# Negated scores under a minimum, a tile's rows turned later, and projections accumulated in pairs

**Profiler page.** One profiled execution on the slowest core, in us unless ns is written; L12 is line 12 of the kernel. 1 busy time (PEld: TensorE's weight loads), 2 busy tenths in 40 slices (PEclk: granted clock), 3 DMA queues, 4 the chain that ended last, 5 costly groups with the idle time before them and its releaser, 6 DMA issues.

```text
span 983.1 us, 17674 instructions
## 1 busy us (share of the span) xinstructions
PE 852.5 (87%) x5718; PEld 560.0 (57%) x5719; DVE 638.3 (65%) x1774; ACT 526.9 (54%) x1287; POOL 313.5 (32%) x478
## 2 busy tenths in 40 slices
PE   7888899999969988898888988889876558999996
PEld 3775775666746655555555555555543327446665
DVE  1644636455456679988889889898987764622225
ACT  2313113222256678897888978889886772122220
POOL 2312100000567745444454444544531001200004
PEclk9879979999989999999999999999995557899998
DMA  9100000113400000000000000000008301011112
GB/s 355 65 1 1 1 1 1 43 43 125 209 1 1 1 2 1 2 2 1 2 1 2 2 1 2 1 2 2 1 2 362 152 22 44 27 43 43 43 49 91
DMA packets 14846, 42.94 MB, mean 44 GB/s; under 512 B 2608, under 2 KB 9776, under 8 KB 13616
## 3 DMA queue, kind: packets, MB, share of 16 engines
q1 hardware_dynamic: 13440, 38.22, 10.3%
q0 software_dynamic: 768, 2.10, 0.7%
q10 hardware_dynamic: 560, 1.64, 0.5%
HBM read 35.92 MB, written 6.03 MB: 43 GB/s over the span
## 4 chain that ended last, share of the span: by engine, by line
PE 54%; ACT 17%; DVE 15%; issue 11%; POOL 2%; DMA 1%; DVEq 0%; ACTq 0%; POOLq 0%; SPq 0%
PE psum L1362 19%; ACT probs_zone L755 7%; PE psum L1184 5%; ACT early L800 5%; PE psum L626 4%; ACT early L807 4%; PE psum L1139 3%; PE psum L685 3%; PE psum L634 3%; PE psum L1194 3%; DVE early L967 2%; PE psum L651 2%; PE psum L436 1%; DVE probs_zone L871 1%; PE psum L609 1%
## 5 line engine op out<-in xcount | busy, mean ns | idle before, releaser
L961 DVE TENSOR_REDUCE mx_t<-psum 128x1 f32<-128x1024 f32 x128 | 156.1, 1220 | 33.7 <-PE psum L685 32.4
L800 ACT ACTIVATE early<-psum,nb_t,sq_all 128x1024 uint8<-128x1024 f32 x128 | 153.9, 1203 | 2.1 <-POOL nb_t L1058 1.7
L755 ACT ACTIVATE probs_zone<-probs_zone,region 128x128 f32<-128x128 f32 x256 | 99.2, 391 | 10.6 <-DVE region L877 10.6
L609 PE MATMUL psum<-region,XT 128*128 128x384 f32 x256 | 98.9, 510 | 1.2 <-DVE region L852 1.2
L1058 POOL TENSOR_SCALAR nb_t<-mx_t,nsq_all 128x1 f32<-128x1 f32 x128 | 33.9, 265 | 193.5 <-DVE mx_t L961 190.5
L685 PE MATMUL psum<-kspT,early 64*128 64x512 bf16 x256 | 56.2, 429 | 44.8 <-DVE early L967 28.1
L967 DVE CAST early<-psum 128x512 f16<-128x512 uint8 x128 | 87.1, 681 | 2.3 <-PE psum L693 2.2
L807 ACT ACTIVATE early<-psum 128x512 f16<-128x512 uint8 x128 | 75.2, 587 | 20.2 <-PE psum L693 20.2
L1362 PE MATMUL psum<-early,region 128*128 128x256 f32 (+4 forms) x464 | 76.5, 356 | 5.0 <-DVE region L1773 3.4
L1362 PE MATMUL psum<-XT,early 128*128 128x512 f32 (+1 forms) x152 | 71.8, 631 | 6.2 <-DMA XT<-in_xT 5.3
L1362 PEld LDWEIGHTS psum<-early,region 128*128 128x128 f32 (+3 forms) x464 | 66.0, 197 | 16.8 <-issue 6.1
(11 more groups left out here) (255 smaller groups left out, 1648.0 us busy)
## 6 DMA issues: line engine op xcount, KB each, us to landing
early<-in_fc SPq DMA_DIRECT2D x16, 256.0 KB, 2.8
region<-in_w_dn SPq DMA_DIRECT2D x1, 4096.0 KB, 32.7
region<-in_w_qkv SPq DMA_DIRECT2D x1, 3072.0 KB, 11.7
region<-in_WoT SPq DMA_DIRECT2D x1, 2048.0 KB, 19.4
early<-x_slots SPq DMA_DIRECT2D x16, 128.0 KB, 2.2
x_slots<-H SPq DMA_DIRECT2D x1, 1920.0 KB, 19.4
y_slots<-early SPq DMA_DIRECT2D x15, 128.0 KB, 1.7
region<-in_b_qkv SPq DMA_DIRECT2D x1, 1536.0 KB, 14.9
```

What stands on the lines that cost most here:

```text
L609: ins = pe.matmul(psum[:, B_ROWS, 0:QKV], XT[:, k, b * P:b * P + P], w_qkv[:, h, k, :], start=(k == 0), stop=(k == KD - 1))
L755: act.activation(sl, sl, ACT.Exp, bias=m_t[:, s % 2, g:g + 1], accum_out=d_t[:, s % 2, g:g + 1]).then_inc(exps_done, 1)
L800: act.activation(c_t[:, g % 2, :], scores_at(g), ACT.Exp, bias=nb_t[:, g % 2:g % 2 + 1], scale=sq_all[:, b, h:h + 1], accum_out=sums_t[:, ...
L961: dve.tensor_reduce(mx_t[:, g % 2:g % 2 + 1], scores_at(g), AX, ALU.max).then_inc(maxed, 1)
```

**Timings so far.**

| What | Before |
| --- | --- |
| median of 3 runs (lowest to highest) | 985.23 us (982.79 to 989.76) |
| the profiled execution: its own time, and its span | 984.91 us, 983.1 us |
| mean granted clock of TensorE | 0.92 |
| busy over the span: TensorE, VectorE, ScalarE, GpSimd | 87%, 65%, 54%, 32% |
| 300 to 330 us (grouped-only): TensorE, VectorE, ScalarE busy | 29.20, 19.89, 19.70 us of 30 |
| 540 to 570 us (merged): TensorE, VectorE, ScalarE busy | 27.84, 27.31, 27.68 us of 30 |
| 570 to 600 us (merged): TensorE, VectorE, ScalarE busy | 25.29, 26.10, 23.38 us of 30 |
| granted clock, 540 to 570 us and 570 to 600 us | 1.00, 0.94 |

**Computes.**

```
scores = einsum('bkgsd,bktd->bkgst', qg, k) * SCALE      # qg: 8 key heads x group of 4
scores = where(causal, scores * key_weights, -inf)
a = softmax(scores, axis=-1)
o = einsum('bkgst,bktd->bkgsd', a, v)                    # -> [tokens, 32 heads * 64]
x = layernorm(x + o @ Wo.T + bo)
```

**Change tried.** Three edits. VectorE's reduction now writes the negated masked scores and takes their minimum, which is the negative of the maximum; the separate negation is gone, and the exponential multiplies its input by -1. In the merged part, `turn_x` and `copy_x` move behind the transposition and the copy of the probabilities of the same iteration. The projection of an even step is left for the odd step after it, where four matmuls accumulate both steps in one bank, and VectorE adds one sum for two steps; `oT1` gets a fourth buffer, and the buffers behind it move.

```
 project(s), TensorE
-    hh = s % KV
+    if not last_of_pair(s):          # s % 2 == 1
+        return
+    hh = s % KV - 1
     pe.wait_ge(values_copied, s + 1)
-    claim(y_bank(s), y_read, s + 1)
-    for j in range(2):
-        ins = pe.matmul(psum[:, y_bank(s), 0:D], oT1[:, s % 3, j * P:j * P + P], WoT1[:, 2 * hh + j, :],
-                        start=(j == 0), stop=(j == 1))
+    claim(y_bank(s), y_read, s // 2 + 1)
+    for n in range(2):
+        for j in range(2):
+            ins = pe.matmul(psum[:, y_bank(s), 0:D], oT1[:, (s - 1 + n) % 4, j * P:j * P + P], WoT1[:, 2 * (hh + n) + j, :],
+                            start=(n == j == 0), stop=(n == j == 1))
 merged part, TensorE's order
     at_head(i, 1, 0, weighted_values)
-    at_tile(i, 5, turn_x)
     at_step(i, 1, turn_rows)
     at_step(i, 3, project)
     at_head(i, 0, 1, head_scores)
     at_head(i, 1, 1, weighted_values)
     at_tile(i, 6, queries)
     at_step(i, 1, scores)
     at_step(i, 2, turn_probs)
+    at_tile(i, 5, turn_x)
     at_head(i, 0, 0, turn_counts)
 merged part, ScalarE's order
     at_head(i, 1, 1, unpack_first)
-    at_tile(i, 5, copy_x)
     at_step(i, 1, copy_rows)
     at_head(i, 0, 0, count_probs)
     at_step(i, 2, copy_probs)
+    at_tile(i, 5, copy_x)
     at_head(i, 0, 0, unpack_first)
 exp_of(s, g), ScalarE
-    act.wait_ge(neg_max, s + 1)
-    act.activation(sl, sl, ACT.Exp, bias=m_t[:, s % 2, g:g + 1], accum_out=...)
+    act.wait_ge(s_read, s + 1)
+    act.activation(sl, sl, ACT.Exp, bias=m_t[:, s % 2, g:g + 1], scale=-1.0, accum_out=...)
 masked_max -> masked_negated, VectorE
-    causal1, 1.0, -3e38, ALU.add, ALU.max, m_t[:, s % 2, g:g + 1])
+    causal1, -1.0, 3e38, ALU.add, ALU.min, m_t[:, s % 2, g:g + 1])
-def negative(s):
-    dve.wait_ge(s_read, s + 1)
-    dve.tensor_scalar(m_t[:, s % 2, :], m_t[:, s % 2, :], -1.0, None, ALU.mult).then_inc(neg_max, 1)
 add_projected(s), VectorE
+    if not last_of_pair(s):
+        return
-    dve.wait_ge(y_full, s + 1)
+    dve.wait_ge(y_full, s // 2 + 1)
```

More of the change, by code:

```diff
@@ L285, in build @@
         q_rows = early[:, 512 + 2 * N:512 + 2 * N + D].rearrange("p (h c) -> p h c", h=HX)
-        oT1 = early[:, 768 + 2 * N:768 + 2 * N + 6 * P].rearrange("p (r n) -> p r n", r=3)
+        oT1 = early[:, 768 + 2 * N:768 + 2 * N + 8 * P].rearrange("p (r n) -> p r n", r=4)
         am = sb("am", [P, 2 * HX])
@@ L298, in build @@
         PAIRED = NB // 2
-        rT_t = early[:, 3584:3584 + N].bitcast(F16).rearrange("p (r c i t) -> p r c i t", r=2, c=PAIRED, i=2)
-        c_t = early[:, 3584 + N:3584 + N + N // 2].bitcast(U8).rearrange("p (r n) -> p r n", r=2)
+        rT_t = early[:, 3840:3840 + N].bitcast(F16).rearrange("p (r c i t) -> p r c i t", r=2, c=PAIRED, i=2)
+        c_t = early[:, 3840 + N:3840 + N + N // 2].bitcast(U8).rearrange("p (r n) -> p r n", r=2)
         I2 = 512
@@ L537, in build @@
         raw_ready, straight_ready, crossed_ready, rope_done = sem("raw_ready"), sem("straight_ready"), sem("crossed_ready"), sem("rope_done")
-        qk_turned, s_full, s_read, neg_max = sem("qk_turned"), sem("s_full"), sem("s_read"), sem("neg_max")
+        qk_turned, s_full, s_read = sem("qk_turned"), sem("s_full"), sem("s_read")
         exps_done, recip_ready, probs_ready = sem("exps_done"), sem("recip_ready"), sem("probs_ready")
@@ L556, in y_bank, with last_of_pair @@
             return 2 if s < E_BEHIND - 4 else B_ROWS
+        def last_of_pair(s):
+            return s % 2 == 1
         def steps_in_order():
@@ L753, in exp_of @@
                 sl = S1[:, s % 2, g * P:g * P + P]
-                act.wait_ge(neg_max, s + 1)
-                act.activation(sl, sl, ACT.Exp, bias=m_t[:, s % 2, g:g + 1], accum_out=d_t[:, s % 2, g:g + 1]).then_inc(exps_done, 1)
+                act.wait_ge(s_read, s + 1)
+                act.activation(sl, sl, ACT.Exp, bias=m_t[:, s % 2, g:g + 1], scale=-1.0, accum_out=d_t[:, s % 2, g:g + 1]).then_inc(exps_done, 1)
             def exp_first(s):
@@ L775, in copy_values @@
                 act.wait_ge(o_full, s + 1)
-                if s >= 3:
-                    act.wait_ge(y_full, s - 2)
-                act.activation(oT1[:, s % 3, :], psum[:, values_bank(s), 0:2 * P], ACT.Copy).then_inc(values_copied, 1)
+                if s >= 4:
+                    act.wait_ge(y_full, s // 2 - 1)
+                act.activation(oT1[:, s % 4, :], psum[:, values_bank(s), 0:2 * P], ACT.Copy).then_inc(values_copied, 1)
             def copy_x(b):
@@ L861, in straight_rows, with masked_negated @@
                                   cos1.unsqueeze(1).to_broadcast([P, GRP + 1, 2, DH // 2]), ALU.mult).then_inc(straight_ready, 1)
-            def masked_max(s):
+            def masked_negated(s):
                 dve.wait_ge(s_full, s + 1)
@@ L885, in add_projected @@
             def add_projected(s):
-                b, hh = s // KV, s % KV
-                dve.wait_ge(y_full, s + 1)
+                if not last_of_pair(s):
+                    return
+                b, hh = s // KV, s % KV - 1
+                dve.wait_ge(y_full, s // 2 + 1)
                 if hh:
-                    dve.wait_ge(y_read, s)
+                    dve.wait_ge(y_read, s // 2)
                 else:
@@ L901, in tile_stats @@
             def tile_stats(b):
-                dve.wait_ge(y_read, KV * (b + 1))
+                dve.wait_ge(y_read, KV // 2 * (b + 1))
                 dve.bn_stats(st[:, b, :], H[:, b, :]).then_inc(query_step, 1)
@@ L993, in merged_dve @@
                 at_tile(i, 7, query_units)
-                at_step(i, 1, masked_max)
+                at_step(i, 1, masked_negated)
                 at_tile(i, 6, query_max)
-                at_step(i, 1, negative)
                 at_tile(i, 6, query_unit)
@@ L1001, in merged_dve @@
             for i in range(E_BEHIND, ITERATIONS):
-                at_step(i, 2, negative)
                 at_tile(i, 5, tile_normalise)
@@ L1960, in _ @@
             sp.dma_start(WoT1, W["WoT1"]).then_inc(s_w["WoT1"], 16)
-            sp.wait_ge(y_full, C_STEPS)
+            sp.wait_ge(y_full, C_STEPS // 2)
             sp.dma_start(W_gu, W["w_gu"]).then_inc(s_w["w_gu"], 16)
```

**Outcome.** The edit cost 1.8% of the run time.

| What | Before | After |
| --- | --- | --- |
| median (lowest to highest) | 987.12 us (982.79 to 989.76), 4 runs | 1001.99 us (997.76 to 1006.52), 4 runs |
| the profiled execution: its own time, and its span | 984.91 us, 983.1 us | 1000.97 us, 999.2 us |
| mean granted clock of TensorE | 0.92 | 0.909 |
| busy: TensorE, VectorE, ScalarE | 852.5, 638.3, 526.9 us | 861.3, 610.2, 528.3 us |

The changed kernel takes 1.0175 times as long, interval 1.0134 to 1.0217. The two medians above alone give 1.015; against 984.25 us, the median of 25 later executions of the kernel before, 1001.99 us is 1.018. VectorE has 28 us less to do and the kernel is 15 to 18 us slower. TensorE executes the same 5,718 matmul records and is busy 9 us longer.

The account below looks back on a forecast made before the run. The prediction took a ring of waits through ScalarE and TensorE, not VectorE, to bound the kernel. Late turn 18 us, negation and saved additions 6, less 12 for the pairing: 12 us less, 973 us (960 to 986 in 8 of 10 cases).

Parts of the forecast that it names:

- 18 us of gain for the late turn: Merged part: turning a tile's rows at the iteration's end saves about 2.7 us in each of seven turning iterations, 18 us.
- 12 us of loss for the pairing: Merged part: projecting two steps together in the odd one costs 0.55 us in each of 21 odd steps, 12 us.
- An even step gives nothing back: Merged part: an even step freed of its projection gains nothing, since its cycle of waits does not run through the projection.
- An odd step loses 0.55 us: Merged part: the odd step's projection lasts 1.03 us more, finds 0.46 us idle, and lengthens the cycle by about 0.55 us.
- In the grouped-only part the dropped negation gains 2 us: Grouped-only part: exponentials waited 10.6 us in all for the negation, mostly here; with TensorE nearly always busy, 2 us gained.
- Negation and saved additions give 4 us in the merged part: Merged part: dropped negation and fewer VectorE additions, which pay mostly in two iterations a tile, together gain 4 us.
- The strongest way to the other side: Doubled projection costs its full 1.03 us in all 32 odd steps: 33 us against 24 us gained, ending at 994 us.

**Why the prediction was wrong.**

It forecast 973 us (960 to 986); the kernel took 1001.99, against 987.12 before. The main cause is the pairing: with a projection for every step again the kernel takes 981.85 us (0.9974 of before), with the pairs 1.0175 of before, so the pairing costs 2.0%, 20 us. It costs them by where the matmuls stand, and half of them through TensorE's granted clock. Two terms of the prediction failed: 18 us of gain for the late turn, which alone gave none, and 12 us of loss for the pairing, which cost 20, since its effects on the clock and on the grouped-only part were put at nothing, while the odd steps that it did price cost less.

- **The late turn saves 18 us.** This step failed. The prediction took the 3.07 us by which a turning iteration (9.69 us) is longer than an ordinary one (6.62) for the price of one wait of 1.69 us and the slow matmuls behind it, and let 2.7 of them go in each of seven iterations, though behind the seventh no next step is left to wait. Alone, the late turn took 983.51 us against 984.25, no difference. About 1.4 us of the 3.07 were a drop of the clock, which the same trace shows in four of these iterations only: in the sixth the same wait of 1.69 us stood in 8.24 us. And the new order makes waits of its own, 0.78 us of TensorE for the copy of the probabilities and 0.59 us of ScalarE for the turned rows, at 8.27 us. At the new place "nothing waits for that bank so soon", said the prediction; the turned probabilities, just ahead, use that bank too. The trace with the late turn alone, of one of its fastest executions, has one drop where that of before has four; why the median shows nothing of that stays open. Beside the pairing the late turn does pay: with the pairing alone the kernel took 1.0302 of before, with all three edits 1.0175, some 12 us that the late turn and the negated minimum share.
- **An even step gives nothing back.** This step failed too: it loses. In the cycle of waits between ScalarE and TensorE that sets an iteration's length the even step is indeed neutral, 6.62 us, while the clock holds. But without the projection TensorE waits 1.3 us there instead of 0.46, and in some iterations, behind a second wait of 0.56 us, its clock falls (0.66 over 5 us). With two matmuls that nothing reads put back into each even step of the merged part, the clock stayed at 1.00 from 410 to 710 us and the time went from 1.0175 to 1.0068 of before: 10.5 us that the prediction had no term for.
- **An odd step loses 0.55 us.** The mechanism was right and the size too large: an ordinary odd iteration measured 0.33 us more (6.95 against 6.62). The four matmuls in one piece last 1.89 us, 0.86 more than two, and not 1.03 more.
- **In the grouped-only part the dropped negation gains 2 us.** By the traces it gains about 1 us: with the negation dropped and a projection for every step, two steps took 8.71 us instead of 8.99. But the prediction put the pairing at nothing there, and that part lost. TensorE is nearly saturated in it (29.20 of 30 us busy before), and a projection that falls whole into one of two steps made them 4.01 and 5.21 us long, 9.22 for two. Put back to one projection per step, still accumulated over two, each took 4.35 us, and the kernel went from 1.0068 to 1.0005 of before, 6 us.
- **Negation and saved additions give 4 us in the merged part.** Not separated: with the late turn and the negated minimum together the kernel took 0.9974 of before (0.9948 to 1.0000), with the late turn alone 1.0005 (0.9968 to 1.0042). The two intervals overlap.
- **The strongest way to the other side** named 994 us by a doubled projection that costs 1.03 us in all odd steps. The side was right and the mechanism was not: the odd steps lost a third of that, and the clock and the grouped-only part did the rest.

The shares of the pairing's 20 us are 10.5 for the emptied even steps, 6 for the grouped-only part, and 3 for what is left (1.0005 less 0.9974), by the traces mostly the longer odd steps. Each is a difference of two ratios with intervals of some 0.2 to 0.4%, so the first two are clear of noise and the third is not. The medians themselves would give 12.7, 4.6 and 2.9 us.

**What to carry to other kernels.**

Work moved out of an engine's idle time is not moved for nothing, even where that idle time is off the cycle of waits that sets the pace: for TensorE, matmuls in a wait also hold the clock, and two half-filled waits can be worth more than a full and an empty one. Before pricing a slow iteration by the wait seen in it, look for the same iteration at full clock elsewhere in the same trace, and price the wait by that one. A trace is one execution: before a drop of the clock in it, or its absence, is taken as typical, see where its time lies among the others. When a user of a shared bank moves, look up who holds the bank at its new place.

**What the runs showed of the hardware.**

More work for TensorE made the kernel faster: 989.34 us with 26 added pairs of matmuls, whose results nothing reads, against 1001.99 us without them. In the changed kernel's even step at 603 us, two iterations after a tile's rows became queries, the granted clock fell to its lower level, 1.2 GHz, behind waits of 1.33 and 0.56 us; TensorE had been busy 5.55 of the 8 us before (597 to 605 us). From 610 to 615 us, with TensorE busy throughout, it was 1.00 again.

The same wait did not always have the same price: in the kernel before, TensorE waited 1.61 to 1.69 us in six turning iterations, and the clock fell behind that wait in four of them (9.64 to 9.70 us) and not in two (8.33 and 8.24 us).
